# Attention with a quantised linear branch: per-head VectorE steps moved to GpSimd and DMA, one shared sum for both products

## The edit

Block maxima and the factors of all 64 tiles are computed once, in and after the first stage. GpSimd normalises, quantises and rounds each tile. The shift by the row maximum is split on GpSimd, transposed by TensorE with the tile, copied by ScalarE and loaded without a trip through DRAM. Attention rows are stored unnormalised; their sums go through DRAM, VectorE inverts them, and GpSimd multiplies a row tile when it is loaded for the out projection. Both products of an output tile are summed in a third bank of ps_s, one add follows on VectorE, and no partial result goes to DRAM; the last batch's stay in SBUF. Scores keep banks 0 and 1. The last pass of the first head loop is unrolled.

```diff
 # SyncE, per head
+    sp.wait_ge(s_or, count)
+    sp.dma_start(sums_dram[...], o_raw[HD:P:32, :]).then_inc(s_sst, 16)
     for j in range(NJ):
-        sp.dma_start(attn_dram[...], o_norm[32 * j:32 * j + HD, :]).then_inc(s_ost, 16)
+        sp.dma_start(attn_dram[...], o_raw[32 * j:32 * j + HD, :]).then_inc(s_ast, 16)
     load_head(...)
+    load_sums(before, up, g)        # waits s_sst; sums_dram -> o_sum, 128 x 16
+    store_inverses(before, up, g)   # waits s_ri; o_recip -> inverse_dram
     if finish:
+        sp.wait_ge(s_an, f + 1); sp.wait_ge(s_ast, 4 * 16 * g); sp.wait_ge(s_rst, 16 * g)
+        sp.dma_start(a_raw[:], attn_dram[...]); 2 x sp.dma_start(a_inv[:, k], inverse_dram[...] broadcast)
+    sp.wait_ge(s_she, g + 2); sp.dma_start(qop[KR:KS, ...], shift_rows[:])
 # GpSimd, per head
+    f_par<-params; f_xn; f_xs; clips f_c2, f_c4, f_c6; two differences; three roundings; two sums; f_qs; f_xb
+    if finish: pool.tensor_tensor(a_tile[:], a_raw[:], a_inv[:], ALU.mult)
+    if last and u == 1: a_tail[...] *= inv_tail[...]     # 2048 columns, twice
+    split_shift(g + 1)              # waits s_nm; three operations of 128 x 16
 # ScalarE, per head
-    if t == 0 and j == 1: f_xn<-f_x
-    if t == 0 and j == 3: copy_values(g)
+    if t == 0 and j == 1: copy_values(g)
-    if t == 14: f_qT<-ps_xb
+    if t == TURN_T and j == 1: shift_rows<-ps_shift; f_qT<-ps_qT          # TURN_T = 10
 # TensorE, per head
-    transpose_shift at t = 10; a_tile products at 12; f_qs transposes at 14; quantised products at 15
+    f_qs and shift transposes at t = 10; quantised products at 12; a_tile products at 12 and 13, same sum
 # VectorE, per head
-    f_amax, f_pow, f_p4, f_scl, f_inv, f_xc, f_mag, f_magc, 4 transposes, o_inv, 2 shift parts, o_tile, f_y
+    if t == 4: wait s_sl; dve.reciprocal(o_recip[:], o_sum[:])
+    if t == SUM_T: o_tile or y_tail <- ps_sum + f_xb                      # SUM_T = 13
 # VectorE, first stage, per chunk
+    tile_amax<-xn   (tensor_reduce, 128 x 1024)
```

More of the change, by code:

```diff
@@ L64, with ring_plan @@
 LOAD = 16 * (4 * NPR + 1)
-TAIL_LOADS = 5
 VE = 2 * HD
+FIRST_TILE = (B - 1) * KB
+NPAR = 2 + 2 * NBLK
+POOL_STEPS = 15
+BANKS = 3
+TURN_T, PRODUCT_T, SUM_T = 10, 12, 13
+def ring_plan():
+    plan = {}
+    for t in range(KB):
+        for j in range(NJ):
+            back = NJ * t + j - 2
+            plan["score", t, j] = (j % 2, ("score",) + ((back // NJ, back % NJ, 0) if back >= 0
+                                                        else (KB - 1, NJ + back, -1)))
+    plan["turned", 0, 0] = (2, ("sum", 0, 0, -1))
+    plan["sum", 0, 0] = (2, ("turned", 0, 0, 0))
+    return plan
+RING = ring_plan()
+TURN_BANK, SUM_BANK = RING["turned", 0, 0][0], RING["sum", 0, 0][0]
+PROBS_BASE = BANKS + 1
 def build(nc, x, wqkT, wqk_rows, wvT, woT, weight, bias, delta_w, delta_act, out):
@@ L74, in build @@
     values_dram = nc.dram_tensor("values", [B * H, P, KB * VE], F32).ap()
-    shift_dram = nc.dram_tensor("shift", [2, S], F16).ap()
     attn_dram = nc.dram_tensor("attn", [B * D, S], F32).ap()
-    base_dram = nc.dram_tensor("base", [B * S, D], F32).ap()
+    sums_dram = nc.dram_tensor("sums", [NG, S], F32).ap()
+    inverse_dram = nc.dram_tensor("inverses", [NG, S], F32).ap()
     with ExitStack() as ctx:
@@ L122, in build @@
         rstd4 = sb("rstd4", [P, TC])
[L123 removed]
+        tile_amax = sb("tile_amax", [P, NG, NBLK])
+        tile_pow = sb("tile_pow", [P, NG, NBLK])
+        params = sb("params", [P, NG, NPAR])
         xn = sb("xn", [P, 2, TC, D])
@@ L134, in build @@
         negmax = sb("negmax", [P, KB])
-        shift_parts = sb("shift_parts", [KB, 2, P], F16)
+        shift_unit = sb("shift_unit", [P, KB])
+        shift_parts = sb("shift_parts", [P, 2, KB], F16)
+        shift_rows = sb("shift_rows", [2 * KB, P], F16)
+        o_sum = sb("o_sum", [P, KB])
+        o_recip = sb("o_recip", [P, KB])
         o_raw = sb("o_raw", [P, QC])
@@ L214, in build @@
         s_on = sem("o_normalised")
-        s_ost = sem("attn_stored")
+        s_ast = sem("attn_rows_stored")
+        s_sst = sem("sums_stored")
+        s_sl = sem("sums_loaded")
+        s_ri = sem("sums_inverse_ready")
+        s_rst = sem("inverses_stored")
         s_fx = [sem(f"f_x_loaded{p}") for p in range(2)]
-        s_fxn = sem("f_xn_ready")
-        s_fxb = sem("f_xb_ready")
-        s_fiv = sem("f_inverse_ready")
+        s_am = sem("tile_amax_ready")
+        s_pa = sem("tile_params_step")
         s_fp = sem("f_pool_step")
[L221 to L225, removed]
+        s_go = sem("pool_passed_wait")
+        s_sgo = sem("sync_passed_wait")
         s_fqT = sem("f_qT_ready")
-        s_fmm = sem("f_product_ready")
-        s_fy = sem("f_y_ready")
-        s_fys = sem("tiles_stored")
+        s_xm = sem("tile_product_ready")
+        s_xe = sem("tile_sum_copied")
+        s_an = sem("attn_tile_normalised")
         s_al = sem("attn_tile_loaded")
-        s_om = sem("o_product_ready")
-        s_oy = sem("out_tile_ready")
+        s_tst = sem("out_tiles_stored")
         s_out = sem("out_stored")
         s_te = sem("tail_loaded_early")
+        s_ta = sem("tail_normalised")
         s_tl = sem("tail_rest_copied")
@@ L247, in loop @@
                     body(0, u, False, False)
-                with eng.Fori(1, H // SLOTS) as i:
+                with eng.Fori(1, H // SLOTS - 1) as i:
                     for u in range(SLOTS):
                         body(i, u, False, False)
+                for u in range(SLOTS):
+                    body(H // SLOTS - 1, u, False, False)
                 with eng.Fori(H // SLOTS, NG // SLOTS - 1) as i:
@@ L263, in max_tiles, with tile_of, ring_wait @@
                     yield t, ahead, tile
+        def tile_of(i, u):
+            g = i * SLOTS + u
+            if isinstance(g, int):
+                return (g + FIRST_TILE) % NG
+            return None
+        def ring_wait(pe, use, g, n):
+            kind, t, j, head = RING[use][1]
+            if kind == "score":
+                pe.wait_ge(s_pr, n + NJ * KB * head + NJ * t + j + 1 + PROBS_BASE)
+            elif kind == "turned":
+                pe.wait_ge(s_fqT, g + head + 1)
+            else:
+                pe.wait_ge(s_xe, g + head + 1)
         def tail_banks():
@@ L331, in load_shift @@
             def load_shift(g, s):
[L333 to L338, removed]
+                sp.wait_ge(s_she, g + 1)
+                sp.dma_start(qop[KR:KS, s, :], shift_rows[:]).then_inc(s_shl, 16)
+            sp.dma_start(f_x[:, 0], xf_dram[FIRST_TILE * P:(FIRST_TILE + 1) * P, :]).then_inc(s_fx[0], 16)
             load_shift(0, 0)
-            def store_base(g):
-                sp.wait_ge(s_fy, g + 1)
-                sp.dma_start(base_dram[bass.ds(g * P, P), :], f_y[:]).then_inc(s_fys, 16)
+            sp.sem_inc(s_tst, 16)
             def store_attn(i, u, count):
-                sp.wait_ge(s_on, 2 * count)
+                sums_row = bass.ds(i * SLOTS + u, 1)
+                sp.wait_ge(s_or, count)
+                sp.dma_start(sums_dram[sums_row, :].rearrange("g (j q) -> (g j) q", j=NJ),
+                             o_raw[HD:P:32, :]).then_inc(s_sst, 16)
                 row = (i // (H // SLOTS)) * D + (i % (H // SLOTS)) * (SLOTS * HD) + u * HD
@@ L349, in store_attn, with load_sums, store_inverses @@
                     sp.dma_start(attn_dram[bass.ds(row, HD), j * QC:(j + 1) * QC],
-                                 o_norm[32 * j:32 * j + HD, :]).then_inc(s_ost, 16)
+                                 o_raw[32 * j:32 * j + HD, :]).then_inc(s_ast, 16)
+            def load_sums(i, u, count):
+                sums_row = bass.ds(i * SLOTS + u, 1)
+                sp.wait_ge(s_sst, 16 * count)
+                sp.dma_start(o_sum[:], sums_dram[sums_row, :]
+                             .rearrange("g (p c) -> (g p) c", p=P)).then_inc(s_sl, 16)
+            def store_inverses(i, u, count):
+                sums_row = bass.ds(i * SLOTS + u, 1)
+                sp.wait_ge(s_ri, count)
+                sp.dma_start(inverse_dram[sums_row, :].rearrange("g (p c) -> (g p) c", p=P),
+                             o_recip[:]).then_inc(s_rst, 16)
             def head(i, u, finish, last):
                 g = i * SLOTS + u
[L354 to L358, removed]
                 before = i if u else i - 1
@@ L361, in head @@
                 first = isinstance(i, int) and i == 0 and u == 0
+                if not (last and u == SLOTS - 1):
+                    follows = g + 1 - H if finish else tile_of(i, u + 1) if isinstance(g, int) else g + 1 + FIRST_TILE
+                    rows = bass.ds(follows * P, P)
+                    sp.wait_ge(s_fp, POOL_STEPS * g)
+                    sp.dma_start(f_x[:, (u + 1) % 2], xf_dram[rows, :]
+                                 ).then_inc(s_fx[(u + 1) % 2], 16)
                 if not first:
-                    store_base(g - 1)
                     store_attn(before, up, g)
[L365 to L375, removed]
```

(199 more changed lines are left out.)

206 lines of the change are left out of this document (86 added, 120 removed).

## The computation

```python
xn = layernorm(x)                        # x: [4, 2048, 256]
q, k, v = (heads(xn @ w.T) for w in (w_q, w_k, w_v))      # 16 heads of 16
attn = concat(softmax(q @ k.T * 16**-0.5) @ v) @ w_o.T
# per block of 32 columns: power-of-two scale from the block's max, values rounded to FP4
ffn = quant(xn, delta_act) @ quant(weight, delta_w).T + bias
out = x + attn + ffn
```

## The kernel as it stood

| | |
|---|---|
| time, median of 3 (lowest, highest) | 3095.3 us (3079.37, 3105.81) |
| profiled execution: time; span | 3098.28 us; 3096.5 us |
| busy: PE, DVE, ACT, POOL | 2979.4, 2748.8, 2370.2, 270.7 us |
| maxima on DVE, 2048 | 2420.1 us, mean 1212 ns |
| Exp on ACT, 4096 | 2226.3 us, mean 596 ns |
| from one head's o_tile sum to the next head's (2039.75, 2082.57 us) | 42.8 us |
| granted clock of PE, 1500 to 2500 us | 0.98 |

### Profiler output for the unedited kernel

The page is one execution under the profiler, slowest core; times in us unless marked ns, Lnnn a source line. Parts: engine busy times, 40 slices in busy tenths (PEclk is TensorE's granted clock), DMA queues, the critical chain, the costliest instruction groups (busy, mean ns, idle before and its releaser), DMA issues.

```text
span 3096.5 us, 77107 instructions
## 1 busy us (share of the span) xinstructions
PE 2979.4 (96%) x26052; PEld 979.1 (32%) x26052; DVE 2748.8 (89%) x3617; ACT 2370.2 (77%) x4424; POOL 270.7 (9%) x396
## 2 busy tenths in 40 slices
PE   7999999999999999999999999999999999999998
PEld 4642233233333323233332323233233323333223
DVE  6569999999999989899998989899899989999961
ACT  3424888788888878788887878788787878788883
POOL 1000010101010001000000100001000100100110
PEclk9987999999999999999999999999999999999996
DMA  6770111011111111111111111111111111111201
GB/s 189 219 217 6 37 38 36 27 39 40 38 37 31 48 49 46 33 48 50 45 40 41 49 42 36 49 48 46 33 48 49 46 33 48 50 45 40 81 22 47
DMA packets 156447, 167.66 MB, mean 54 GB/s; under 512 B 27152, under 2 KB 130832, under 8 KB 155792
## 3 DMA queue, kind: packets, MB, share of 16 engines
q1 hardware_dynamic: 156032, 162.24, 18.3%
HBM read 102.90 MB, written 58.98 MB: 52 GB/s over the span
## 4 chain that ended last, share of the span: by engine, by line
PE 88%; issue 4%; ACT 3%; DVE 2%; SPq 1%; DMA 1%; ACTq 0%; POOL 0%; POOLq 0%; DVEq 0%
PE ps_o L639 37%; PE ps_s L653 35%; PE ps_m L612 7%; PE ps_s L586 3%; ACT probs L530 2%; DVE maxes L883 2%; PE ps_x L681 2%; PE ps_m L594 2%; PE ps_x L696 2%; ACT o_raw L520 1%; SPq L292 1%; PE ps_x L690 0%; PE ps_x L620 0%; PE ps_m L723 0%; PE ps_m L559 0%
## 5 line engine op out<-in xcount | busy, mean ns | idle before, releaser
L530 ACT ACTIVATE probs<-ps_s 128x512 f32<-128x512 f32 x4096 | 2226.3, 596 | 568.6 <-PE ps_s L653 520.6
L883 DVE TENSOR_REDUCE maxes<-ps_m 128x1 f32<-128x1024 f32 x2048 | 2420.1, 1212 | 169.1 <-PE ps_m L612 147.9
L653 PE MATMUL ps_s<-qop,kop 50*128 50x512 f16 x4096 | 1447.8, 393 | 70.8 <-issue 33.7
L612 PE MATMUL ps_m<-kop,qop 48*128 48x512 f16 x4096 | 1378.0, 394 | 11.3 <-DVE maxes L883 6.3
L639 PE MATMUL ps_o<-probs,vop 128*32 128x256 f32 x16384 | 1326.9, 399 | 5.4 <-ACT probs L530 0.4
L653 PEld LDWEIGHTS ps_s<-qop,kop 50*128 50x128 f16 x4096 | 353.7, 93 | 1203.6 <-ACT probs L530 1078.0
L639 PEld LDWEIGHTS ps_o<-probs,vop 128*32 128x32 f32 x16384 | 332.6, 109 | 592.4 <-issue 541.8
L612 PEld LDWEIGHTS ps_m<-kop,qop 48*128 48x128 f16 x4096 | 351.4, 93 | 142.1 <-DVE maxes L883 114.7
L442 POOL TENSOR_TENSOR f_xb<-f_x,bias_b 128x256 f32<-128x256 f32 x64 | 46.7, 730 | 1111.1 <-DVE f_y L995 898.6
L586 PE MATMUL ps_s<-xT,wqk 128*128 128x512 f32 x256 | 119.8, 616 | 6.8 <-DVE split L860 5.4
L449 POOL TENSOR_TENSOR f_u<-f_xc,f_magc 128x256 f32<-128x256 f32 x64 | 46.5, 727 | 763.9 <-DVE f_magc L981 763.9
(11 more groups left out here) (93 smaller groups left out, 783.0 us busy)
## 6 DMA issues: line engine op xcount, KB each, us to landing
qop<-parts SPq DMA_DIRECT2D x384, 64.0 KB, 2.2
kop<-parts SPq DMA_DIRECT2D x384, 64.0 KB, 2.2
parts<-split SPq DMA_DIRECT2D x64, 256.0 KB, 3.5
values<-vbuf SPq DMA_DIRECT2D x16, 1024.0 KB, 5.9
vop<-values SPq DMA_DIRECT2D x64, 256.0 KB, 2.7
x_in<-x SPq DMA_DIRECT2D x16, 512.0 KB, 6.6
f_x<-x SPq DMA_DIRECT2D x64, 128.0 KB, 2.1
base<-f_y SPq DMA_DIRECT2D x63, 128.0 KB, 1.7
```

Of the source, the lines that this page charges most:

```text
L530: act.activation(probs[:, t % 2, j], ps_s[:, j % 2], ACT.Exp, scale=SCALE).then_inc(s_pr, 1)
L612: mm = pe.matmul(ps_m[:, p, c], qop[MAX_ROW:MAX_ROW + KR, s, tile * P:(tile + 1) * P], kop[MAX_ROW:MAX_ROW + KR, s, (2 * p + c) * QC:(2 * ...
L653: pe.matmul(ps_s[:, j % 2], kop[0:KS, u, t * P:(t + 1) * P], qop[0:KS, u, j * QC:(j + 1) * QC], start=True, stop=True).then_inc(s_sc, 1)
L883: dve.tensor_reduce(maxes[:, par, tile, p:p + 1], ps_m[:, p], AX.XY, ALU.max).then_inc(s_mx, 1)
```

## Forecast, written ahead of the run

TensorE and ScalarE were taken to pace each other in the head stage, at 2.47 us a key tile. 64 x (1.0 + 0.3 - 0.4) = 58 us gained, less 16 us, nets about 42 us: 3,052 us, range 2,990 to 3,110.

## Timing with the edit

Slower: a run takes 1.2% more time than it did.

The changed kernel takes 3122.88 us (median of 4, 3117.88 to 3129.08), the kernel before 3098.45 us beside it: a ratio of 1.012, 95% interval 1.0086 to 1.0155. It is slower by 24 us, where a gain of about 42 us was forecast.

The account below looks back on a forecast made before the run.

Parts of the forecast that it names:

- a gain of about 42 us: Whole kernel: 58 us gained over 64 heads, 16 us given back; faster by over 1% had chance 0.57.
- the size of the new wait: Head stage, VectorE's reciprocal: sums land about 11 us after the copy, just as VectorE needs them; 0.4 us per head allowed.
- 5.87 us for twelve loads: SyncE's queue ahead of the sums' load: 3.20 us and 2.67 us of issue for twelve head loads, plus stores.
- strongest way to the other side: Head stage: sums 2 us late stall maxima and TensorE by 1.6 us more per head, about 100 us, giving 3,155 us.
- VectorE's work was mostly off the path: Head stage: VectorE loses about 3 us of small operations per head, but only about 1.0 us each is gained.
- TensorE's transposes and products: Head stage, TensorE: these stay as they were, with no gain or loss counted.
- The 0.3 us for ScalarE: Head stage: ScalarE loses a 0.6 us normalisation and gains a smaller shift copy, perhaps 0.3 us gained per head.
- the added maxima by block: Projection stage: row maxima by block added there may cost 10 us.
- 6 us forecast: Tail: GpSimd's multiply costs 6 us once.
- net of 0.9 us a head: Head stage, per head: 1.0 us from VectorE plus 0.3 us from ScalarE less 0.4 us for the new wait.

## Afterwards

### Why the prediction was wrong

**The main cause: VectorE waits in most heads for a small load that SyncE issues too late, and TensorE waits with it.** The change sends each head's softmax sums through DRAM and loads them back for a reciprocal on VectorE. It issues that load behind the thirteen loads of a later head, and so it lands 1.84 us after VectorE is ready in one head of the trace; 47 heads have such a wait, 80.6 us in all (a 48th, of 12.7 us in the last loop pass, is there also with the load moved). With this load alone issued ahead of the thirteen, and nothing else altered, the kernel took 3048.16 us in place of 3122.88 us: 74.7 us lost to the wait, more than the 50 us that the rest of the change then gains. With the load left where the change put it and VectorE's reciprocal two key tiles later it took 3056.21 us, so it is the wait that costs, and not the order of the loads.

**The step that failed is the size of the new wait.** The forecast saw the load behind the head's loads, let it land about 11 us after the copy of the sums, "just when VectorE reaches the reciprocal", and allowed 0.4 us a head. In the head read, VectorE was ready 11.2 us after the copy, as forecast, but the sums landed 13.0 us after it (2065.83 to 2078.86): 9.1 us of issue for the eighteen stores and loads ahead, 1.7 us of gaps between them, 2.2 us from issue to landing. How the forecast came to 11 us beyond the 5.87 us for twelve loads is not written out, so which of these it had too small stays open; a tie of the two times was priced almost as if it went well. A typical wait cost 1.36 us of a head, and all of them 72.0 us of the head stage (a spell of slow clock behind ten of them included), where 0.4 us a head made 26 us. The forecast's own strongest way to the other side, sums that come 2 us late, named the mechanism and nearly the wait of 1.84 us; it asked about 100 us more for it, and an outcome slower by over 1% had a chance of only 0.15.

**That VectorE's work was mostly off the path was right, and its size somewhat high.** The forecast gave 1.0 us a head for some 3 us of small operations taken off VectorE. With the wait removed the inner head fell from 42.83 to 41.94 us, 0.89 us less; with nine transposes put back on VectorE in that kernel it rose by 0.76 us, and the time by 50.4 us. TensorE and ScalarE exchange score banks at 2.45 us a key tile, two maxima need 2.32 us, and VectorE's other work counts only where it exceeds what is left. But not all of the 0.89 us is VectorE's. Behind the copy of o_raw, 42 Exp blocks took 26.53 us before (2051.03 to 2077.56), 0.75 us above the pace of 2.455 us for four, and 44 blocks 27.24 us with the wait removed (2019.84 to 2047.08), 0.23 us above it: 0.5 us a head lies there, where VectorE's small steps stand. The other 0.4 us lies in the rest of the head (22 blocks in 16.30 us, then 20 in 14.69 us), where TensorE's products are; the forecast had left TensorE's transposes and products as they were, and which of their new places gave this was not tried.

**The 0.3 us for ScalarE did not come.** The forecast gave 0.3 us a head for a 0.6 us normalisation that left ScalarE at the start of each head. Before, six Exp blocks with that and the copy of o_raw between them took 4.34 us (2046.69 to 2051.03), 0.66 us more than six blocks at 2.45 us for four. With the wait removed, four blocks with the copy alone took 3.17 us (2016.67 to 2019.84), 0.72 us more. The copy, now two blocks earlier, stands 0.49 us for TensorE's last product of the head before.

**The rest was small.** The first stage took 3.7 us more, where 10 us were allowed for the added maxima by block. In the last pass GpSimd's multiply of the last batch takes 4.54 and 4.48 us ahead of the shift, and TensorE stands 6.9 us for it, as against 6 us forecast; with the load moved two heads of that pass are longer by 4.3 and 7.7 us.

**That the kernel with the load moved came out at 3048 us, beside the 3,052 us forecast, is in part luck.** The forecast's net of 0.9 us a head is near the 0.89 us measured because two of its terms that are not there in this kernel, 0.3 us gained on ScalarE and 0.4 us lost to the wait, nearly cancel. The first 60 heads gained 44.2 us in all (2617.8 to 2573.6 us between copies), less than 60 times 0.89 us, since heads at the edge of a loop pass gained less on average. And 15.9 us of the difference between the two profiled runs is the slow clock in the last head of the kernel before (57.4 us in place of 41.5 us), which no term of the forecast has. (The forecast's sum itself is a little off: 3095.3 less 42 us is 3,053 us.)

The Trainium skill, on the page "DMA: Bandwidth & Descriptors", section "Rules for kernel authors", says to issue a DMA early and wait on its semaphore late. Both halves agree here: in place of 3122.88 us the load issued earlier gave 3048.16 us, the wait placed two tiles later 3056.21 us.

The Trainium skill's "GPSIMD Engine Reference", section "Specifications", has GpSimd share its SBUF interfaces with VectorE, with contention for VectorE instructions of two SBUF inputs or in a two-port mode. The maxima read PSUM, and their mean of 1,212 and 1,219 ns shows none of it.

### What to carry to other kernels

When a small result goes out and back by DMA, add up the whole queue of the issuing engine ahead of the second transfer, gaps included (9.1 us of issue and 1.7 us of gaps here), and the landing time; if it comes out level with the consumer, count it as late, and move it to the front of the queue. An engine with idle time on average can still stall the others: VectorE fell from 89% to 84% busy, and one wait of about 2 us in mid-head cost more (1.36 us) than 2.5 us of removed work gave (0.89 us at most). Price work taken off an engine by the waits that other engines have for it, not by its busy time: 0.5 us a head here in the tiles where the work stood, and 0.76 us when 2.0 us were put back. And look at the granted clock of the whole run before two kernels are compared: one slow head was 15.9 us.

### What was not expected of the hardware

In 10 of the 47 waits for the sums the loss was larger than in the others. From the reciprocal to the sum of the head's output tile it is 23.52 us as a rule in the later batches, and 24.6 to 24.8 us behind 7 of 38 waits; in the first batch it is 22.5 us, and 23.71, 23.82 and 25.05 us behind 3 of 9. The stretches of one of them (us, then busy time of PE, PEld, DVE, ACT, POOL, the granted clock, DMA share, GB/s) show a slower TensorE behind the wait:

```profile
2023.00:2033.00 10.00, 9.96 (x100) 3.02 (x96) 8.67 (x8) 8.77 (x17) 0.00 (x0) 1.00 0.40 107
2033.00:2037.00 4.00, 2.35 (x26) 0.80 (x24) 2.77 (x4) 2.20 (x4) 0.00 (x0) 1.00 0.14 37
2037.00:2041.00 4.00, 4.00 (x28) 0.67 (x24) 3.20 (x3) 2.28 (x5) 0.00 (x0) 0.57 0.24 66
2041.00:2045.00 4.00, 3.99 (x42) 1.33 (x44) 3.60 (x4) 3.70 (x8) 0.73 (x1) 1.00 0.01 4
```

TensorE was busy for 2.35 of 4 us around the wait, and in the next 4 us its granted clock was 0.57 on average, near the lower of its two levels (1.2 of 2.4 GHz); score matmuls took 0.60 us there in place of 0.39 us. The size of the wait does not settle it: one of 1.89 us was followed by the slow stretch, others of 2.15 and 2.27 us were not. The ten sum to about 14 us of the 72.0 us. In the last head of the kernel before, the low level lasted longer, 0.50 from 3018 to 3023 us and 0.56 on to 3065 us, with PE shown as busy nearly all the time. The page "TensorE: Matmul & The Clock Gate" of the Trainium skill, section "What's actually happening", knows these two levels alone, which agrees with the rows: the longest slow stretch that was read, 46 us in the last head of the kernel with the reciprocal two tiles later, stands at 0.50.

GpSimd's time differs with the pair of operations. On 128x256 numbers in float32, clipping (minimum, maximum) took 0.40 us, and rounding (add a large number, then its negative) 1.07 to 1.08 us, though both are one tensor_scalar with two constants. Rounding also writes over its input, which clipping does not; the two were not separated.
